# Two attention-and-experts layers on eight cores: the low queries of layer 2 by a fused VectorE operation from PSUM

## Chip, cores, metric

One Trainium2 chip, eight cores, one program on all of them. The batch of 16 sequences is split, two per core, and the cores exchange nothing. The metric is the device time of the slowest core, in microseconds.

## What is computed

Two layers on x of 16 x 128 x 128, in fp32. Each has self-attention, cross-attention to a context of the same shape, and a mixture of experts; 16 heads of 8 features. The core of the reference:

```python
def _L1_xattn_ref(x, encoder_output, tgt_mask, src_mask, ...):   # the second layer
    xn = rmsnorm(x, norm1_w)
    h = x + mha(xn, xn, xn, tgt_mask, sa_wq, sa_wk, sa_wv, sa_wo)
    hn = rmsnorm(h, norm2_w)
    h = h + mha(hn, encoder_output, encoder_output, src_mask, ca_wq, ca_wk, ca_wv, ca_wo)
    hn = rmsnorm(h, norm3_w)
    return h + moe_ffn(hn, gate_w, exp_w1, exp_w2, sh_w1, sh_w2)
# mha: q, k, v = projections; scores = q k^T / sqrt(8), masked with NEG; softmax; times v; projection
# moe_ffn: the two best of 8 experts by their gates, and a shared expert; silu
# the first layer: biases in its projections, no masks, layernorm after each addition, relu experts
```

## The kernel before

Each core has two batch elements (b = 0, 1) and four attention stages (st 0 and 1: self and cross of layer 1; st 2 and 3: of layer 2). Layer 1's experts come between st 1 and st 2, layer 2's at the end. Tiles are one sequence (128 tokens) wide, and the two elements are interleaved so that one's matrix work covers the other's vector work.

The order of all this is written out by hand in the string ORDER: some 640 pieces named `name.b.st` or `name.b.st.part`. Each engine's program goes through the string and issues the pieces that are its own, in that sequence; semaphores hold the data dependences. So moving a piece in ORDER moves it in its engine's queue alone, and what stands behind a waiting piece on an engine waits too.

A stage of one element runs so:

- `kproj` and `qproj` (PE) project keys and values, and the queries into the PSUM bank TB, its first 256 columns (two sets of heads, a = 0, 1).
- Keys and queries are split into a high part, rounded to the matmul's fp32r, and a low part, what the rounding left. `kh` (ACT) and `ab` (DVE) make the keys' parts, AB. `ka` (DVE, two tiles in st 0 and 2) and `kc` (POOL, the rest) multiply them by a column of 0 and 1 per head, into A (L780, L1065); `kb` (POOL) copies A's high part to KB (L1089).
- `qh` (ACT) copies the queries rounded into QH; `qa` (DVE, `queries_hi`, L795) multiplies QH by the parity columns QM (j = 0, 1) into QA. `qf` (ACT, L664 in layer 2) copies the same queries unrounded into QF. `ql` (POOL, `queries_lo`) subtracts, QL = QF - QH on the 64 rows of the low part (L1073), and multiplies QL by QM into QB (L1077).
- `s1` (PE, g = 0 to 3) makes the first scores, from QA and A, for the row maxima `mx` (DVE, L801). `nm` (DVE) makes the negative shift from four of them, `nt` (PE, L454) transposes it into TB's upper half, `sc` and `sd` (ACT, DVE) copy it into QB. `s2` (PE, L485, L487) makes the final scores, transposed, with the shift in them: QA with A, QB with KB. `ex` (ACT) takes the exponential, `av` (PE) multiplies by the values, with a column of ones for the sum.
- `ot0`, `ot1` (DVE, ACT) copy the result, `tk` (PE) transposes it, `nr` (DVE) divides (AN), `hb`, `at`, `op` (PE, ACT, PE) project it, `rs` (DVE) adds the residual and makes the moments, `pw` (POOL) the root, `yn` (DVE) normalises, `fm` (PE) transposes, `ns` (ACT) scales into XT, from which the next stage starts. `mz`, `cw` (st 2, 3) add what a wholly masked row needs.
- `w0` to `w3` (PE, L355) are fillers: matmuls on zeros whose result nobody reads.

The experts: `h` (PE), `hr` (ACT), `hs` (DVE, layer 2), `y` (PE), `ad` (DVE) per expert.

Before the change, `s1` with g = 0 waits for one count of qa, which comes when both halves of QA are done; `nt` with a = 0 waits for qf; `s2` with u = 0 waits for ql.

Of the kernel before, what the change touches and what calls it, by code (L numbers as in the profile page):

```python
# [97 lines left out]
nt.1.0.0 w2.1.0 s1.1.0.3 mx.1.0.2 hb.0.0 sc.1.0.0 sd.1.0.0 at.0.0 mx.1.0.3 w3.0.0 nm.1.0.1 op.0.0
s2.1.0.0 rs.0.0 pw.0.0 nt.1.0.1 sd.1.0.1 kh.0.1 ex.1.0.0 yn.0.0 ab.0.1 sc.1.0.1 s2.1.0.1 va.0.1
ex.1.0.1 av.1.0.0 s2.1.0.2 kc.0.1 fm.0.0 ns.0.0 s2.1.0.3 av.1.0.1 ot0.1.0 qproj.0.1 ex.1.0.2  # L100
ex.1.0.3 av.1.0.2 av.1.0.3 qh.0.1 ot1.1.0 kb.0.1 w1.0.1 tk0.1.0 tk1.1.0 qa.0.1 s1.0.1.0 s1.0.1.1
nr.1.0 s1.0.1.2 mx.0.1.0 hb.1.0 qf.0.1 mx.0.1.1 kproj.1.1 at.1.0 op.1.0 mx.0.1.2 nm.0.1.0
s1.0.1.3 w3.1.0 nt.0.1.0 w2.0.1 kh.1.1 rs.1.0 sd.0.1.0 ql.0.1 af.0.0 mx.0.1.3 pw.1.0 sc.0.1.0
s2.0.1.0 yn.1.0 fm.1.0 nm.0.1.1 s2.0.1.1 ab.1.1 nt.0.1.1 ex.0.1.0 ns.1.0 sc.0.1.1 ex.0.1.1
av.0.1.0 qproj.1.1 sd.0.1.1 s2.0.1.2 s2.0.1.3 va.1.1 qh.1.1 w1.1.1 qa.1.1 kc.1.1 s1.1.1.0
ex.0.1.2 mx.1.1.0 av.0.1.1 av.0.1.2 ot0.0.1 ex.0.1.3 av.0.1.3 s1.1.1.1 tk0.0.1 ot1.0.1 qf.1.1
mx.1.1.1 nm.1.1.0 tk1.0.1 kb.1.1 s1.1.1.2 nr.0.1 nt.1.1.0 ql.1.1 mx.1.1.2 w2.1.1 s1.1.1.3 hb.0.1
w3.0.1 sc.1.1.0 sd.1.1.0 mx.1.1.3 af.1.0 at.0.1 op.0.1 nm.1.1.1 s2.1.1.0 ex.1.1.0 nt.1.1.1 rs.0.1
s2.1.1.1 sc.1.1.1 sd.1.1.1 pw.0.1 ex.1.1.1 av.1.1.0 yn.0.1 s2.1.1.2 fm.0.1 s2.1.1.3 av.1.1.1
ns.0.1 h.0.0.0 ex.1.1.2 lg.0.0 ex.1.1.3 av.1.1.2 af.0.1 ib.0 av.1.1.3 h.0.0.1 rank.0.0 hr.0.0.0  # L110
ot1.1.1 ot0.1.1 h.0.0.2 le.0.0 y.0.0.0 gates.0.0 hr.0.0.1 gt.0.0 ad.0.0.0 tk0.1.1 tk1.1.1 gc.0.0
b2.0.0 xb.0.0 h.0.0.3 nr.1.1 hr.0.0.2 y.0.0.1 hb.1.1 ad.0.0.1 y.0.0.2 at.1.1 ad.0.0.2 op.1.1
hr.0.0.3 rs.1.1 pw.1.1 h.0.0.4 hr.0.0.4 y.0.0.3 h.0.0.5 hr.0.0.5 yn.1.1 fm.1.1 y.0.0.4 h.0.0.6
ad.0.0.3 af.1.1 masks.0 y.0.0.5 ns.1.1 ad.0.0.4 h.0.0.7 hr.0.0.6 hr.0.0.7 lg.1.0 rank.1.0
ad.0.0.5 h.1.0.0 y.0.0.6 le.1.0 hr.1.0.0 h.1.0.1 gates.1.0 y.0.0.7 gt.1.0 hr.1.0.1 gc.1.0 y.1.0.0
ad.0.0.6 ad.0.0.7 j1.0.0 pw.0.2 b2.1.0 h.1.0.2 ad.1.0.0 xb.1.0 y.1.0.1 h.1.0.3 j2.0.0 hr.1.0.2
pw.0.3 yn.0.2 ad.1.0.1 hr.1.0.3 y.1.0.2 fm.0.2 ns.0.2 h.1.0.4 hr.1.0.4 qproj.0.2 qh.0.2 kproj.0.2
h.1.0.5 kh.0.2 y.1.0.3 ad.1.0.2 qa.0.2 y.1.0.4 ab.0.2 h.1.0.6 ad.1.0.3 ka.0.2 hr.1.0.5 va.0.2
y.1.0.5 kc.0.2 ad.1.0.4 ad.1.0.5 s1.0.2.0 s1.0.2.1 mx.0.2.0 h.1.0.7 mx.0.2.1 nm.0.2.0 hr.1.0.6
s1.0.2.2 qf.0.2 s1.0.2.3 mx.0.2.2 nt.0.2.0 y.1.0.6 hr.1.0.7 y.1.0.7 mx.0.2.3 sd.0.2.0 nm.0.2.1  # L120
sc.0.2.0 ql.0.2 ad.1.0.6 nt.0.2.1 ad.1.0.7 kb.0.2 s2.0.2.0 sc.0.2.1 j1.1.0 pw.1.2 ex.0.2.0
# [6 lines left out]
s1.0.3.0 s1.0.3.1 sc.1.2.1 sd.1.2.1 s1.0.3.2 mx.0.3.0 mx.0.3.1 nm.0.3.0 kb.0.3 ql.0.3 mx.0.3.2
s2.1.2.2 s1.0.3.3 s2.1.2.3 nt.0.3.0 mx.0.3.3 mz.1.2 sd.0.3.0 ex.1.2.2 ex.1.2.3 av.1.2.1 nm.0.3.1
cw.1.2 av.1.2.2 av.1.2.3 sc.0.3.0 ot1.1.2 ot0.1.2 nt.0.3.1 s2.0.3.0 sc.0.3.1 tk0.1.2 tk1.1.2  # L130
s2.0.3.1 kproj.1.3 sd.0.3.1 ex.0.3.0 nr.1.2 hb.1.2 s2.0.3.2 ex.0.3.1 at.1.2 op.1.2 rs.1.2 kh.1.3
ex.0.3.2 pw.1.4 s2.0.3.3 mz.0.3 cw.0.3 yn.1.3 ex.0.3.3 av.0.3.0 av.0.3.1 av.0.3.2 ot0.0.3
av.0.3.3 fm.1.3 tk0.0.3 ot1.0.3 tk1.0.3 ns.1.3 qproj.1.3 ab.1.3 kc.1.3 nr.0.3 qh.1.3 qf.1.3
va.1.3 hb.0.3 at.0.3 op.0.3 qa.1.3 w1.1.3 s1.1.3.0 rs.0.3 pw.0.5 mx.1.3.0 yn.0.4 s1.1.3.1
s1.1.3.2 mx.1.3.1 fm.0.4 s1.1.3.3 kb.1.3 ns.0.4 nm.1.3.0 ql.1.3 lg.0.1 nt.1.3.0 h.0.1.0 mx.1.3.2
sc.1.3.0 mx.1.3.3 hr.0.1.0 sd.1.3.0 nm.1.3.1 h.0.1.1 s2.1.3.0 ex.1.3.0 nt.1.3.1 sc.1.3.1 s2.1.3.1
hs.0.1.0 h.0.1.2 rank.0.1 y.0.1.0 hr.0.1.1 sd.1.3.1 s2.1.3.2 le.0.1 ex.1.3.1 s2.1.3.3 mz.1.3
ad.0.1.0 ex.1.3.2 av.1.3.0 av.1.3.1 av.1.3.2 hs.0.1.1 gates.0.1 ex.1.3.3 hr.0.1.2 ot0.1.3
av.1.3.3 h.0.1.3 cw.1.3 hs.0.1.2 tk0.1.3 ot1.1.3 tk1.1.3 y.0.1.1 h.0.1.4 nr.1.3 hb.1.3 hr.0.1.3
# [1070 lines left out]
```

## Time and profile before

| | |
|---|---|
| Median of 3 runs | 153.91 us (153.0 to 154.57) |
| The profiled execution, its own time | 153.11 us |
| Its span on the slowest core, which the trace shows | 151.3 us |
| Spans of the eight cores | 150.0 to 151.3 us |
| Granted TensorE clock, all cores | 1.00 |
| Instructions | 3380 |

A row of the timeline gives the start, the time from the first start to the last end of the merged instructions, the engine, the line, the operation, output and input, the count, and in brackets the idle time before it with what ended that. Times count from the start of the span. In the views the matmuls' ends are modelled.

### The profile page before, as it was taken

The numbers are of one execution on the slowest core, as the hardware profiler recorded it, in microseconds if no ns is written. First come the engines' busy times: TensorE is split into PE (matmuls) and PEld (weight loads), VectorE is DVE, ScalarE is ACT, GpSimd is POOL, SyncE is SP. The second block draws the span as 40 slices with busy tenths as digits, with TensorE's granted clock in tenths as the row PEclk, the third lists the DMA queues.
The fourth block names the chain that finished last, engine by engine and source line by source line (L and its number), as shares of the span: only waits on it lengthen the run. The fifth ranks groups of instructions, "written<-read, shape, count | busy, mean of one in ns | idle before, by whom it ended". The sixth has DMA issues, their size and how long they took to land.

```text
span 151.3 us, 3380 instructions; the slowest of 8 cores (150.0 to 151.3 us)
## 1 busy us (share of the span) xinstructions
PE 140.6 (93%) x1202; PEld 116.1 (77%) x1202; DVE 103.1 (68%) x320; ACT 74.9 (49%) x209; POOL 50.0 (33%) x102
## 2 busy tenths in 40 slices
...
DMA packets 7088, 12.16 MB, mean 80 GB/s; under 512 B 920, under 2 KB 2080, under 8 KB 7072
## 3 DMA queue, kind: packets, MB, share of 16 engines
...
q14 instruction: 6, 0.05, 0.1%
...
## 4 chain that ended last, share of the span: by engine, by line
PE 75%; DVE 16%; issue 3%; DMA 2%; ACT 1%; POOL 1%; DVEq 0%; POOLq 0%
PE SC L545 21%; PE TB L565 10%; PE OB L565 9%; DVE MX L801 6%; PE SC L485 4%; PE SC L487 3%; PE OB L498 3%; PE SC L430 3%; DMA XF<-x_feat 2%; PE SC L355 2%; PE TB L512 2%; PE SC L498 2%; PE TB L406 2%; PE SC L482 1%; PE OB L526 1%
## 5 line engine op out<-in xcount | busy, mean ns | idle before, releaser
L680 ACT ACTIVATE PT<-SC 128x512 f32<-128x512 f32 x32 | 18.7, 597 | 10.3 <-PE SC L487 9.8
L1108 POOL TENSOR_TENSOR RD<-RE,EXPN 128x1 f32<-128x1 f32 x12 | 6.6, 551 | 50.2 <-DVE RE L874 25.3
L717 ACT ACTIVATE HT<-SC,CV 128x128 f32<-128x128 f32 x64 | 18.2, 367 | 9.5 <-PE SC L545 8.6
L485 PE MATMUL SC<-QA,A 128*128 128x256 f32 x64 | 20.6, 346 | 0.6 <-DVE QB L827 0.6
L722 ACT ACTIVATE HT<-SC 128x512 f32<-128x512 f32 x18 | 10.4, 597 | 17.0 <-PE SC L545 10.7
L545 PE MATMUL SC<-XT,W1b 128*128 128x128 f32 x144 | 18.4, 276 | 0.0
L801 DVE TENSOR_REDUCE MX<-SC 128x4 f32<-128x512 f32 x24 | 16.1, 686 | 2.8 <-PE SC L430 2.4
L545 PEld LDWEIGHTS SC<-XT,W1b 128*128 128x128 f32 x144 | 17.1, 192 | 0.2 <-issue 0.2
L545 PE MATMUL SC<-XT,W1a 128*128 128x128 f32 x128 | 17.2, 279 | 0.0
L988 DVE SCALAR_TENSOR_TENSOR HT<-HT,SC 128x512 f32<-128x512 f32 x18 | 12.1, 684 | 7.4 <-ACT HT L722 7.2
L487 PE MATMUL SC<-QB,KB 128*128 128x256 f32 x64 | 16.4, 281 | 0.0
L545 PEld LDWEIGHTS SC<-XT,W1a 128*128 128x128 f32 x128 | 15.5, 192 | 0.7 <-issue 0.4
L1065 POOL TENSOR_SCALAR A<-AB,CV 128x256 fp32r<-128x256 f32 x24 | 11.5, 493 | 13.8 <-DVE AB L769 9.7
L485 PEld LDWEIGHTS SC<-QA,A 128*128 128x128 f32 x64 | 12.4, 194 | 2.4 <-issue 1.5
L487 PEld LDWEIGHTS SC<-QB,KB 128*128 128x128 f32 x64 | 12.1, 190 | 0.4
L430 PE MATMUL SC<-A,QA 128*128 128x512 f32 x24 | 12.1, 536 | 0.2 <-issue 0.2
L1089 POOL TENSOR_SCALAR KB<-A 64x512 fp32r<-64x512 f32 x16 | 10.0, 622 | 2.4 <-DVE A L780 1.3
L565 PE MATMUL TB<-W2b,HT 128*128 128x128 f32 x80 | 10.6, 275 | 0.0
L795 DVE TENSOR_SCALAR QA<-QH,CV 128x256 fp32r<-128x256 f32 x16 | 7.2, 489 | 4.0 <-ACT QH L664 2.1
L565 PEld LDWEIGHTS TB<-W2b,HT 128*128 128x128 f32 x80 | 9.7, 192 | 0.0
L698 ACT ACTIVATE XT<-OB,CV 128x128 f32<-128x128 f32 x10 | 4.1, 406 | 9.7 <-PE OB L526 9.7
L565 PE MATMUL TB<-W2a,HT 128*128 128x128 f32 x64 | 8.5, 275 | 0.0
...
## 6 DMA issues: line engine op xcount, KB each, us to landing
...
```

The costliest lines, as they stand in the source:

```text
L430: pe.matmul(o[:], QA[b][:, a, j, :], A[b][:, a], start=st < 2, stop=True, skip_group_check=True).then_inc(s1[b], 1)
L485: pe.matmul(half, A[b][:, a, 2 * c2 + cc, :], QA[b][:, a], start=st < 2, stop=False, skip_group_check=True)
L487: i = pe.matmul(half, KB[b][:, a, 2 * c2 + cc, :], QB[b][:, a], start=False, stop=True, skip_group_check=True)
L545: i = pe.matmul(SC[x % 2][b][:, c * S:(c + 1) * S], W1[l][:, e, c * 128:(c + 1) * 128], XT[(1, 4)[l]][b][:], start=True, stop=True)
L565: i = pe.matmul(y_bank(b, x), HT[x % 2][b][:, c, :], W2[l][:, e, c, :], start=c == 0, stop=c == HC - 1, skip_group_check=True)
L680: act.activation(PT[b][:, u, :], s2_bank(b, u)[:], ACT.Exp, scale=SCALE).then_inc(ex[b], 1)
L717: i = act.activation(HT[x % 2][b][:, c, :], SC[x % 2][b][:, c * S:(c + 1) * S], ACT.Relu, bias=B1[:, e, c:c + 1])
L722: act.activation(HT[x % 2][b][:].rearrange("p c t -> p (c t)"), SC[x % 2][b][:], ACT.Tanh, scale=0.5).then_inc(th[b], 1)
L801: dve.tensor_reduce(MX[b][:, a, j, :], s1_bank(b, g)[:].rearrange("p (c k) -> p c k", c=CS), AX.X, ALU.max).then_inc(mx[b], 1)
L988: dve.scalar_tensor_tensor(HT[x % 2][b][:].rearrange("p c t -> p (c t)"), HT[x % 2][b][:].rearrange("p c t -> p (c t)"), 1.0, SC[x % 2][b] ...
L1065: i = pool.tensor_scalar(A[b][:, :, c, :], AB[b][:], col(CM + c), 1.0, ALU.mult, ALU.mult)
L1089: pool.tensor_scalar(KB[b][0:HALF, h].rearrange("p c t -> p (c t)"), A[b][hi_rows(h), h].rearrange("p c t -> p (c t)"), 1.0, 1.0, ALU.mult ...
```

## The change

In layer 2 (st 2 and 3) there is no QF and no QL any more. `ql` becomes a piece of DVE: for each parity j one scalar_tensor_tensor that reads the queries from PSUM, multiplies by the parity column and subtracts QA, into QB. It waits for qp (the projection) and for both halves of QA. In layer 1 `qf` and `ql` stay as they were.

`qa` now counts each half of QA by itself, in all four stages; `s1` waits for the first half with g = 0 and for the second with g = 1. `mz`, which overwrites TB's first columns, waits for ql. The transposition `nt` waits for qf in layer 1 alone.

ORDER is written anew: the four `qf` pieces of layer 2 are gone, one filler `w1.1.2` is added, and many pieces have moved. The core of the diff, with the parts of ORDER that matter below:

```diff
 ORDER = """
-kproj.0.0 kh.0.0 va.0.0 ab.0.0 qproj.0.0 kproj.1.0 qh.0.0 ka.0.0 kc.0.0 qf.0.0 w0.0.0 qa.0.0
-w1.0.0 s1.0.0.0 kb.0.0 kh.1.0 s1.0.0.1 ab.1.0 mx.0.0.0 mx.0.0.1 qproj.1.0 s1.0.0.2 nm.0.0.0
...
-nr.0.2 qproj.1.2 kh.1.2 va.1.2 kproj.0.3 ab.1.2 qh.1.2 kc.1.2 kh.0.3 hb.0.2 at.0.2 op.0.2 qf.1.2
-qa.1.2 ka.1.2 rs.0.2 s1.1.2.0 mx.1.2.0 s1.1.2.1 s1.1.2.2 ql.1.2 s1.1.2.3 pw.0.4 mx.1.2.1 yn.0.3
...
+kproj.0.0 qproj.0.0 kh.0.0 ab.0.0 qh.0.0 qproj.1.0 va.0.0 qa.0.0 kproj.1.0 w0.0.0 qf.0.0 kc.0.0
+ka.0.0 w1.0.0 kh.1.0 ab.1.0 kb.0.0 ql.0.0 s1.0.0.0 s1.0.0.1 mx.0.0.0 mx.0.0.1 s1.0.0.2 nm.0.0.0
...
+qproj.1.2 qh.1.2 kproj.1.2 nr.0.2 hb.0.2 va.1.2 kproj.0.3 qa.1.2 kh.1.2 ab.1.2 ka.1.2 at.0.2
+ql.1.2 op.0.2 kc.1.2 kh.0.3 w1.1.2 s1.1.2.0 rs.0.2 s1.1.2.1 mx.1.2.0 pw.0.4 mx.1.2.1 s1.1.2.2
+yn.0.3 kb.1.2 nm.1.2.0 fm.0.3 mx.1.2.2 ab.0.3 ns.0.3 nt.1.2.0 s1.1.2.3 qproj.0.3 sd.1.2.0
...
 """
...
-                    pe.wait_ge(qa[b], st + 1)
+                    pe.wait_ge(qa[b], 2 * st + 1)
...
+                if g == 1:
+
+                    pe.wait_ge(qa[b], 2 * st + 2)
...
+                pe.wait_ge(ql[b], st + 1)
                 pe.matmul(TB[b][:, 0:H * VW], MZ[:, st % 2, b, :],
...
-                    pe.wait_ge(qf[b], st + 1)
+                    if st < 2:
+                        pe.wait_ge(qf[b], st + 1)
...
             def queries_hi(b, st):
                 dve.wait_ge(qh[b], st + 1)
                 for j in range(JS):
-                    i = dve.tensor_scalar(QA[b][:, :, j, :], QH[b][:], col(QM + j), None, ALU.mult)
-                i.then_inc(qa[b], 1)
+                    dve.tensor_scalar(QA[b][:, :, j, :], QH[b][:], col(QM + j), None, ALU.mult)\
+                        .then_inc(qa[b], 1)
+
+            def queries_lo(b, st):
+
+                dve.wait_ge(qp[b], st + 1)
+                dve.wait_ge(qa[b], 2 * st + 2)
+                for j in range(JS):
+                    i = dve.scalar_tensor_tensor(
+                        QB[b][0:HALF, :, j, :], TB[b][0:HALF, 0:2 * S].rearrange("p (a t) -> p a t", a=2),
+                        CV[0:HALF, QM + j:QM + j + 1], QA[b][0:HALF, :, j, :], ALU.mult, ALU.subtract)
+                i.then_inc(ql[b], 1)
...
+                elif name == "ql" and of[0] >= 2:
+                    queries_lo(b, *of)
...
-                elif name == "ql":
+                elif name == "ql" and of[0] < 2:
                     queries_lo(b, *of)
```

What moves on each engine, in the places that matter (before, then after):

- PE, start: `kproj.0.0 qproj.0.0 kproj.1.0 w0 w1 s1.0.0.0 s1.0.0.1 qproj.1.0 s1.0.0.2`; then `kproj.0.0 qproj.0.0 qproj.1.0 kproj.1.0 w0 w1 s1.0.0.0 s1.0.0.1 s1.0.0.2`.
- DVE, 1.0: `nm.1.0.0 nr.0.0 mx.1.0.2 sd.1.0.0`; then `nm.1.0.0 mx.1.0.2 nr.0.0 sd.1.0.0`.
- PE, 1.1: `s2.0.1.2 s2.0.1.3 w1.1.1 s1.1.1.0 av.0.1.1 av.0.1.2 av.0.1.3 s1.1.1.1`; then `s2.0.1.2 w1.1.1 s1.1.1.0 s2.0.1.3 s1.1.1.1 av.0.1.1 av.0.1.2 av.0.1.3`.
- DVE, 1.2: `va.1.2 ab.1.2 qa.1.2 ka.1.2 rs.0.2 mx.1.2.0`; then `va.1.2 qa.1.2 ab.1.2 ka.1.2 ql.1.2 rs.0.2 mx.1.2.0`.
- DVE, 1.2 and 0.3: `mx.1.2.3 qa.0.3 va.0.3 nm.1.2.1 sd.1.2.1 mx.0.3.0`; then `mx.1.2.3 nm.1.2.1 va.0.3 qa.0.3 sd.1.2.1 ql.0.3 mx.0.3.0`.
- DVE, 0.3: `mx.0.3.2 mx.0.3.3 sd.0.3.0 nm.0.3.1 cw.1.2 ot0.1.2 sd.0.3.1`; then `mx.0.3.2 sd.0.3.0 cw.1.2 ot0.1.2 mx.0.3.3 nm.0.3.1 nr.1.2 sd.0.3.1 va.1.3`.
- DVE, 1.3: `nr.0.3 va.1.3 qa.1.3 rs.0.3`; then `nr.0.3 qa.1.3 ql.1.3 rs.0.3`.
- DVE: the masks for layer 2 (`masks.0`) move from among the additions of layer 1's experts to ahead of the first `rank`.

## Rows read from the trace of the kernel before

**Rows 1.** The page: span, and part 1, busy time and share of each engine.
```profile
span 151.3 us, 3380 instructions; the slowest of 8 cores (150.0 to 151.3 us)
PE 140.6 (93%) x1202; PEld 116.1 (77%) x1202; DVE 103.1 (68%) x320; ACT 74.9 (49%) x209; POOL 50.0 (33%) x102
```
**Rows 2.** Windows: length, busy PE, PEld, DVE, ACT, POOL (instructions), clock, DMA share, GB/s.
```profile
43.00:66.00 23.00, 23.00 (x216) 22.06 (x209) 13.67 (x60) 14.87 (x54) 2.67 (x6) 1.00 0.05 17
...
84.00:88.00 4.00, 2.14 (x17) 1.71 (x16) 3.82 (x11) 1.91 (x7) 2.10 (x4) 1.00 0.00 0
88.00:94.00 6.00, 4.98 (x32) 2.85 (x31) 5.79 (x17) 2.47 (x6) 4.93 (x10) 1.00 0.01 1
```
**Rows 3.** Timeline of PE: its three large waits for DVE.
```profile
37.78 0.33 PE L454 MATMUL TB<-CV,NM 128*128 128x128 f32 x1 [0.71 <-DVE NM L809]
...
87.84 0.39 PE L429 MATMUL SC<-MA,IDB 128*128 128x512 bf16 x1 [1.20 <-DVE A L780]
...
94.19 0.33 PE L454 MATMUL TB<-CV,NM 128*128 128x128 f32 x1 [0.41 <-DVE NM L813]
```
**Rows 4.** Groups by line and form: busy us, mean ns | idle before, releaser.
```profile
L833 DVE COPY OT<-OB 128x256 f32<-128x256 f32 x8 | 3.3, 418 | 1.0 <-PE OB L498 1.0
...
L790 DVE COPY VA<-SC 128x128 f32<-128x128 f32 x8 | 2.3, 284 | 0.1
...
L765 DVE SCALAR_TENSOR_TENSOR AB<-SC,CV,AB 64x128 fp32r<-64x128 f32 x8 | 2.8, 350 | 0.2
...
L1077 POOL TENSOR_SCALAR QB<-QL,CV 64x256 fp32r<-64x256 f32 x16 | 7.6, 479 | 0.8
...
L1073 POOL TENSOR_TENSOR QL<-QF,QH 64x256 f32<-64x256 f32 x8 | 5.8, 727 | 4.5 <-ACT QF L664 2.3 <-ACT QF L661 1.9
...
L664 ACT ACTIVATE QF<-TB 128x256 f32<-128x256 f32 x4 | 1.5, 384 | 0.0
```
**Rows 5.** Timeline of DVE and POOL in layer 2: head-masked keys, low queries, QA.
```profile
71.38 0.91 DVE L780 TENSOR_SCALAR A<-AB,CV 128x256 fp32r<-128x256 f32 x2
...
86.50 1.29 DVE L780 TENSOR_SCALAR A<-AB,CV 128x256 fp32r<-128x256 f32 x2
86.88 0.75 POOL L1073 TENSOR_TENSOR QL<-QF,QH 64x256 f32<-64x256 f32 x1
...
92.45 1.10 DVE L795 TENSOR_SCALAR QA<-QH,CV 128x256 fp32r<-128x256 f32 x2
```
**Rows 6.** Timeline, layer 2: what stands behind the places of ql.
```profile
87.81 0.29 DVE L891 TENSOR_TENSOR X<-OB,X 128x128 f32<-128x128 f32 x1
...
88.55 1.28 DVE L801 TENSOR_REDUCE MX<-SC 128x4 f32<-128x512 f32 x2
...
93.67 0.46 DVE L813 TENSOR_SCALAR NM<-MX,MF 128x8 fp32r<-128x8 f32 x1
...
94.99 1.29 DVE L801 TENSOR_REDUCE MX<-SC 128x4 f32<-128x512 f32 x2
...
98.23 0.23 DVE L813 TENSOR_SCALAR NM<-MX,MF 128x8 fp32r<-128x8 f32 x1
...
100.14 0.38 PE L482 MATMUL SC<-MA,IDB 128*128 128x512 bf16 x1
```
**Rows 7.** Timeline of DVE: the residual of 0.3.
```profile
107.75 0.29 DVE L891 TENSOR_TENSOR X<-OB,X 128x128 f32<-128x128 f32 x1 [0.30 <-PE OB L521]
```
**Rows 8.** Timeline of PE, start: query projections of element 0, then element 1.
```profile
5.44 1.06 PE L406 MATMUL TB<-XF,WA 128*128 128x128 f32 x4
...
9.59 0.60 PE L406 MATMUL TB<-XF,WA 128*128 128x128 f32 x4
```
**Rows 9.** Timeline, layer 1: AN of 0.0, its transposition, NM of 1.1.
```profile
18.16 0.29 DVE L857 TENSOR_TENSOR AN<-TB,RS 128x128 f32<-128x128 f32 x1
...
18.85 0.27 PE L517 MATMUL OB<-CV,AN 128*128 128x128 f32 x1
...
37.03 0.69 DVE L809 TENSOR_SCALAR NM<-MX 128x8 fp32r<-128x8 f32 x1
```

More of the change, by code:

```diff
@@ L98 @@
[L98 to L121, printed above, removed]
@@ L128 @@
[L128 to L139, printed above, removed]
@@ new lines @@
+s2.0.0.2 s2.0.0.3 ex.0.0.2 qa.1.0 s1.1.0.0 mx.1.0.0 av.0.0.1 ex.0.0.3 av.0.0.2 ot0.0.0 av.0.0.3
+s1.1.0.1 ot1.0.0 s1.1.0.2 x0.0 tk0.0.0 mx.1.0.1 nm.1.0.0 ql.1.0 tk1.0.0 mx.1.0.2 kproj.0.1
+nt.1.0.0 w2.1.0 s1.1.0.3 nr.0.0 sd.1.0.0 sc.1.0.0 hb.0.0 mx.1.0.3 w3.0.0 nm.1.0.1 at.0.0 kb.1.0
+op.0.0 rs.0.0 kh.0.1 s2.1.0.0 nt.1.0.1 sd.1.0.1 ex.1.0.0 s2.1.0.1 av.1.0.0 pw.0.0 sc.1.0.1 va.0.1
+s2.1.0.2 yn.0.0 fm.0.0 ex.1.0.1 ns.0.0 s2.1.0.3 av.1.0.1 qproj.0.1 ex.1.0.2 ex.1.0.3 qh.0.1
+ab.0.1 av.1.0.2 av.1.0.3 kc.0.1 ot0.1.0 w1.0.1 af.0.0 ot1.1.0 qa.0.1 tk0.1.0 tk1.1.0 s1.0.1.0
@@ new lines @@
+qf.0.1 s1.0.1.1 kproj.1.1 nr.1.0 hb.1.0 mx.0.1.0 mx.0.1.1 s1.0.1.2 mx.0.1.2 at.1.0 nm.0.1.0
+op.1.0 nt.0.1.0 ql.0.1 rs.1.0 sc.0.1.0 kh.1.1 w2.0.1 sd.0.1.0 kb.0.1 s1.0.1.3 w3.1.0 s2.0.1.0
+pw.1.0 mx.0.1.3 yn.1.0 fm.1.0 ns.1.0 s2.0.1.1 nm.0.1.1 nt.0.1.1 ab.1.1 kc.1.1 va.1.1 qproj.1.1
+sd.0.1.1 ex.0.1.0 sc.0.1.1 af.1.0 qh.1.1 av.0.1.0 qa.1.1 ex.0.1.1 s2.0.1.2 w1.1.1 s1.1.1.0
+mx.1.1.0 ex.0.1.2 s2.0.1.3 s1.1.1.1 av.0.1.1 mx.1.1.1 qf.1.1 ql.1.1 ot0.0.1 av.0.1.2 kb.1.1
+ex.0.1.3 av.0.1.3 nm.1.1.0 s1.1.1.2 tk0.0.1 ot1.0.1 tk1.0.1 nt.1.1.0 ib.0 mx.1.1.2 nr.0.1 w2.1.1
@@ new lines @@
+sd.1.1.0 s1.1.1.3 hb.0.1 sc.1.1.0 w3.0.1 at.0.1 mx.1.1.3 op.0.1 nm.1.1.1 s2.1.1.0 nt.1.1.1 rs.0.1
+sd.1.1.1 pw.0.1 ex.1.1.0 s2.1.1.1 sc.1.1.1 ex.1.1.1 yn.0.1 av.1.1.0 s2.1.1.2 fm.0.1 s2.1.1.3
+ns.0.1 av.1.1.1 ex.1.1.2 af.0.1 ex.1.1.3 masks.0 h.0.0.0 lg.0.0 rank.0.0 h.0.0.1 av.1.1.2
+hr.0.0.0 av.1.1.3 ot0.1.1 ot1.1.1 le.0.0 h.0.0.2 hr.0.0.1 y.0.0.0 gates.0.0 gt.0.0 tk0.1.1 gc.0.0
+tk1.1.1 b2.0.0 ad.0.0.0 hr.0.0.2 xb.0.0 h.0.0.3 nr.1.1 y.0.0.1 hb.1.1 ad.0.0.1 at.1.1 y.0.0.2
+op.1.1 h.0.0.4 hr.0.0.3 rs.1.1 y.0.0.3 h.0.0.5 pw.1.1 yn.1.1 ad.0.0.2 hr.0.0.4 fm.1.1 ad.0.0.3
```

49 lines of the change are left out of this document (33 added, 16 removed).

## The prediction

> **What bounds the kernel now.** I read the page first, for the whole span. PE is busy for 140.6 of 151.3 us, VectorE (DVE) for 103.1, ScalarE (ACT) for 74.9, GpSimd (POOL) for 50.0 [rows 1]. That average hides stages with different limits, so the second view is the windows. In the first expert layer (43 to 66 us) PE is busy for all 23.0 us: nothing on another engine can shorten that stretch. In layer 2's attention it is the other way round: from 84 to 88 us PE works 2.14 of 4.00 us while DVE works 3.82, and from 88 to 94 us DVE works 5.79 of 6.00 us [rows 2]. There DVE's queue sets the pace, and that is where the change puts new DVE work.
>
> The third view is the timeline of PE, read for its idle time. The three large waits are for DVE: 0.71 us at 37.78 for a shift NM of layer 1, 1.20 us at 87.84 for the head-masked keys A, 0.41 us at 94.19 for another NM [rows 3]. Each is followed by scores, so a later DVE is a later PE.
>
> **Prices.** The operation to come reads 64 x 256 fp32 from PSUM and 64 x 256 from SBUF, with a scalar per partition. The trace has none of that shape. The nearest: a copy of 256 elements out of PSUM takes 418 ns, one of 128 elements 284 ns, and the same form of operation (PSUM, column scalar, second tensor) at 128 elements takes 350 ns [rows 4]. 128 more elements cost 418 - 284 = 134 ns, so 350 + 134 = 484 ns. The lower bound is the plain copy, 418; the upper is two halves of 350, 700. I take 0.48: 0.96 us for the pair of one stage and element, 3.84 us for the four pairs (bounds 3.3 and 5.6).
>
> The Trainium skill (VectorE: DVE Perf Modes, section on the TRN2 errata) has VectorE's PSUM-to-SBUF cost as 120 cycles plus one per element at 0.96 GHz; for 256 elements that gives an estimate of 0.39 us, and four pairs would be 3.1 us instead of 3.84. The copy measured 418 ns where that table has 392, so the measurement decides.
>
> Removed, per stage and element: the copy QF on ACT, 384 ns, and on POOL one subtraction of 727 ns and two products of 479 ns, 1.69 us [rows 4]. None of it is awaited by PE in the trace's large waits, so taking it away gives time only where it slowed something. It did slow DVE: the pair of A operations took 0.91 us at 71.38, but 1.29 us at 86.50, where QL started on POOL at 86.88 [rows 5]. So 0.38 us comes back there.
>
> **Layer 2, place by place.** (Pieces are named as in the order; 1.2 is element 1, stage 2.)
>
> ql.1.2 stands between ka.1.2 and rs.0.2. DVE's queue behind it gets later by 0.96 - 0.38 = 0.58 us: the residual X now at 87.81, the two MX at 88.55 [rows 6] and the normalisation behind them. PE's scores themselves can start as today, when A is there, but they are then short of a consumer, and PE waits about 0.6 us longer in front of fm.0.3. The added filler w1.1.2 (three matmuls) falls into the wait of 1.20 us [rows 3] and costs nothing; without that wait it would cost what its three matmuls take.
>
> Then the new order pays back. NM of 1.2 starts at 93.67 [rows 6], behind QA of 0.3 (1.10 us for two [rows 5]) and a VA copy (0.28 [rows 4]). Now it goes ahead of both: 93.67 + 0.58 - 1.10 - 0.28 = 92.87, ahead of PE's need, and the wait of 0.41 goes. VA and the first half of QA follow: 92.87 + 0.46 + 0.28 + 0.55 = 94.2, with gaps 94.3 to 94.4. The scores of 0.3, which now wait for that half alone, start there, at 0.0 to 0.1 behind today. So the first pair is almost free.
>
> ql.0.3 stands in front of the MX of 0.3. The other half of QA ends near 94.9, the shift copy near 95.2, ql at 96.15: MX at 96.15 instead of 94.99 [rows 6], 1.16 late. PE has two scores of element 1 and its values to do meanwhile. But NM of 0.3, now at 98.23, also falls behind two operations moved ahead of it (cw.1.2 and ot0.1.2; at most 0.42 each, by the copy [rows 4]): 98.23 + 1.16 + 0.84 = 100.23, ends 0.23 later, and its transposition comes just before the second scores of 0.3, which start at 100.14 today [rows 6]. They start at 100.55 to 100.6: **+0.4 us** that nothing pays back.
>
> ql.1.3 stands in front of rs.0.3. A VA copy left that stretch (0.28), so X at 107.75 is pushed by 0.68, of which DVE's idle 0.30 in front of it [rows 7] takes up some: +0.38 us on the normalisation that the last expert layer waits for. PE is never idle from there on, so it stays. ql.0.2 falls into the expert layer, where PE is saturated: 0, and 0.96 if DVE were late there. Layer 2: **+0.78** (bounds: -0.4, when both places find cover and only A's relief counts; +2.5, when three pairs are paid in full, 2.88 - 0.38).
>
> **The rest of the order.** qproj.1.0 moves from behind the first scores to ahead of kproj.1.0. Four such matmuls took 1.06 us at 5.44 and 0.60 at 9.59 [rows 8]; the fillers that used to run in that slow stretch are pushed into the fast one, so I charge the difference, +0.46 (bounds 0 and 1.06). In 1.0, an MX (0.64, half of 1.28 [rows 6]) moves ahead of nr.0.0. AN ends at 18.45 and PE takes it at 18.85 [rows 9]: 0.40 of slack, +0.24 (bounds 0 and 0.64). In 1.1, PE takes two scores ahead of the remaining second scores and values of 0.1, and qa counts each half: MX, and NM behind it, can come earlier than 37.03, and the wait of 0.71 goes: -0.71 (bounds 0, and 1.17 if NM's 0.69 also falls to 0.23, as at 98.23 [rows 3, 6, 9]). The masks move into DVE's idle time before the first experts: 0, as the experts keep PE full. Layer 1: 0.46 + 0.24 - 0.71 = -0.01.
>
> **Sum.** +0.78 - 0.01 = +0.77 us. The profiled execution took 153.11 us (span 151.3 and 1.8 around it), so it would take 153.9. The three runs have a median of 153.91, 0.8 above that execution, so I forecast the median at 153.9 + 0.77 = **154.7 us**; alone, this case spans 153.5 to 155.7. One per cent, about what a measurement of this kernel can tell from no change, is 1.54 us: the borders are 152.4 and 155.4.
>
> **Rivals.**
>
> *Faster: the relief outweighs the load.* POOL's work slowed DVE not only in A: NM took 0.46 us at 93.67 against 0.23 at 98.23 [rows 6]. If the queue from 84 to 94 us becomes shorter in spite of ql, the waits of 1.20 and 0.41 and A's 0.38 all go: 153.9 + 0.70 (start and nr.0.0) - 0.71 - 1.99 = 151.9. It decides where MX of 1.2 starts: at or before 88.55. Against it: 0.96 is more than any relief that the rows show. The Trainium skill (GPSIMD Engine Reference, Specifications) says that GpSimd shares its SBUF interfaces with VectorE and contends with its two-port modes and with two SBUF inputs. By that rule A, QA and NM all profit, and the trace agrees for A, 0.91 against 1.29.
>
> *Slower: ql is on the path in full.* From 88 to 94 us DVE has 0.21 us free. If NM, moved forward, does not catch up and the first scores of 0.3 start after 94.9 rather than at 94.4, three pairs are paid: 153.9 - 0.01 + 2.88 - 0.38 = 156.4. For it: rows 2. Against it: the order moves QA behind NM just there.
>
> *Slower: PE loses speed in the longer wait.* PE would stand about 1.5 us in front of fm.0.3; today it stood 1.20 us with the granted clock at 1.00 after it [rows 2, 3]. If the work from 88 to 94 us (4.98 us) ran as slowly as the matmuls at 5.44, up to 4 us would be added, more than half behind DVE's own waits: 154.7 + 1.5 = 156.2.
>
> *No effect:* what moves off ACT and POOL was not awaited, and DVE finds cover everywhere: 153.9, inside the forecast's span.
>
> **Chances.** The forecast with "no effect" 0.52, relief 0.23, full load 0.20, lost speed 0.05. Of relief's outcomes 0.18 lie under 152.4; of full load 0.17 and of the forecast 0.05 above 155.4, with lost speed 0.27. So faster 0.18, same 0.55, slower 0.27. Leaving out the outer half of relief (0.11) and of the slower cases (0.09), the range is 151.9 to 156.5.
>
> **What would show it.** Each new pair at 0.93 to 1.0 us. The A pair of 1.2 at 0.9. MX of 1.2 starting 0.6 after its scores allow, a PE wait of over 1 us in front of fm.0.3. No wait for the second NM of 1.2. MX of 0.3 about 1.2 later than today against the scores of 1.2, and the first expert of layer 2's last stage 0.8 later against the end of the first layer. The gap at 37.78 gone, the first scores 0.4 to 0.5 later. If the pairs take 0.7 each, or if PE shows no wait in front of fm.0.3, the prediction is wrong in its main step.

## The result and the profile after

The changed kernel takes 154.86 us (median of 20 runs) where the kernel before, run beside it, takes 153.4: the ratio is 1.0079, 95% interval 1.0052 to 1.0105. That is 1.2 us more, and less than the one per cent that the prediction drew as its border. The ratios here and below leave out executions that took over 1.5% more than the kernel's fastest, or in which the cores of one die ran longer at a lower clock.

The page of the kernel after, its span and part 1 [rows 1]. The profiled execution's slowest core was core 4, whose first scores came about 2 us later than on the others; all other readings are from core 5 (span 151.9 us), as in the kernel before.

```profile
span 153.8 us, 3379 instructions; the slowest of 8 cores (151.2 to 153.8 us)
PE 142.7 (93%) x1205; PEld 117.0 (76%) x1205; DVE 107.7 (70%) x328; ACT 74.0 (48%) x205; POOL 43.9 (29%) x90
```

The work went where the change says: DVE has 4.6 us more, POOL 6.1 us less, ACT 0.9 less. The windows of core 5, set to the same places as [rows 2] (the second half of layer 2 begins 0.92 us earlier here: the transposition fm.1.2 starts at 82.01 us, at 82.93 before):

```profile
42.00:65.00 23.00, 23.00 (x215) 21.97 (x208) 13.11 (x59) 14.64 (x53) 2.95 (x6) 1.00 0.02 7
83.10:87.10 4.00, 3.29 (x20) 2.04 (x19) 3.72 (x12) 1.52 (x6) 1.11 (x2) 1.00 0.00 0
87.10:93.10 6.00, 4.27 (x25) 2.86 (x23) 5.75 (x17) 1.62 (x4) 3.55 (x7) 1.00 0.01 3
```

DVE is as full as before in both stretches (3.72 of 4.00, 5.75 of 6.00). PE's waits, from its timeline on core 5 [rows 3, 6]:

```profile
36.66 0.27 PE L459 MATMUL TB<-CV,NM 128*128 128x128 f32 x1
...
82.01 0.33 PE L531 MATMUL OB<-CV,YN 128*128 128x128 f32 x1
...
86.80 0.38 PE L432 MATMUL SC<-MA,IDB 128*128 128x512 bf16 x1 [0.44 <-DVE A L785]
...
89.43 0.33 PE L531 MATMUL OB<-CV,YN 128*128 128x128 f32 x1 [1.09 <-DVE YN L935]
...
93.00 0.27 PE L459 MATMUL TB<-CV,NM 128*128 128x128 f32 x1
...
94.10 0.38 PE L432 MATMUL SC<-MA,IDB 128*128 128x512 bf16 x1 [0.49 <-DVE QA L800]
...
100.06 0.38 PE L487 MATMUL SC<-MA,IDB 128*128 128x512 bf16 x1
...
110.58 0.33 PE L531 MATMUL OB<-CV,YN 128*128 128x128 f32 x1 [0.78 <-DVE YN L935]
```

The wait for NM of layer 1 is gone, that for A fell from 1.20 to 0.44 us, that for the second NM of 1.2 is gone. Much longer are those in front of fm.0.3, 1.09 us (0.17 before), and of fm.0.4, 0.78 (0.20 before); new is 0.49 in front of the scores of 0.3, for QA. What stands on DVE and POOL behind these waits (timeline, core 5, [rows 5, 6, 7, 9]):

```profile
35.99 0.18 DVE L824 TENSOR_SCALAR NM<-MX 128x8 fp32r<-128x8 f32 x1
...
85.52 0.84 DVE L785 TENSOR_SCALAR A<-AB,CV 128x256 fp32r<-128x256 f32 x2
86.40 0.87 DVE L808 SCALAR_TENSOR_TENSOR QB<-TB,CV,QA 64x256 fp32r<-64x256 f32 x2
87.19 0.27 DVE L906 TENSOR_TENSOR X<-OB,X 128x128 f32<-128x128 f32 x1
...
89.29 0.65 DVE L828 TENSOR_SCALAR NM<-MX,MF 128x8 fp32r<-128x8 f32 x1
...
92.23 0.49 DVE L828 TENSOR_SCALAR NM<-MX,MF 128x8 fp32r<-128x8 f32 x1
92.76 0.42 DVE L835 TENSOR_SCALAR CA<-NM 128x16 f32<-128x16 f32 x1
...
93.29 1.41 DVE L800 TENSOR_SCALAR QA<-QH,CV 128x256 fp32r<-128x256 f32 x2
...
95.06 0.87 DVE L808 SCALAR_TENSOR_TENSOR QB<-TB,CV,QA 64x256 fp32r<-64x256 f32 x2
95.85 1.27 DVE L816 TENSOR_REDUCE MX<-SC 128x4 f32<-128x512 f32 x2
...
109.88 0.64 DVE L935 TENSOR_SCALAR YN<-X,RD 128x128 f32<-128x128 f32 x1
...
88.60 1.31 POOL L1106 TENSOR_SCALAR KB<-A 64x512 fp32r<-64x512 f32 x2
...
91.31 1.84 POOL L1082 TENSOR_SCALAR A<-AB,CV 128x256 fp32r<-128x256 f32 x4 [1.39 <-issue]
93.24 1.31 POOL L1106 TENSOR_SCALAR KB<-A 64x512 fp32r<-64x512 f32 x2
...
109.83 1.31 POOL L1106 TENSOR_SCALAR KB<-A 64x512 fp32r<-64x512 f32 x2
```

A fused pair takes 0.87 us. But the eye should rest on four other operations, which nobody changed: NM 0.65 us instead of 0.23 [rows 6], CA 0.42 (0.17 before), the query pair 1.41 (1.10 before [rows 5]), YN 0.64 (0.42 before). Each runs beside a GpSimd operation out of SBUF: the key copy KB, or the split of the keys A.

The same stretches in the profiled executions, between starts on PE, the last one to PE's end (median of the eight cores, us; of f3 the three cores whose clock was 1.00 throughout):

| kernel | kproj.0.1 to first expert | first expert to fm.1.2 | to fm.0.3 | to fm.1.3 | to fm.0.4 | rest |
|---|---|---|---|---|---|---|
| before | 25.63 | 39.80 | 7.14 | 14.37 | 5.52 | 38.95 |
| after | 24.73 | 39.90 | 7.42 | 15.05 | 6.11 | 38.96 |
| e1 layer 1 order | 24.73 | 39.90 | 7.15 | 14.36 | 5.52 | 38.96 |
| e2 layer 2 only | 25.34 | 39.79 | 7.43 | 15.04 | 6.10 | 38.96 |
| e3 order alone | 24.73 | 39.90 | 7.66 | 14.56 | 5.52 | 38.96 |
| e4 operation alone | 25.34 | 40.03 | 7.48 | 14.69 | 6.22 | 38.96 |
| f1 short ql | 24.73 | 39.89 | 6.98 | 14.98 | 5.58 | 38.96 |
| f2 short KB | 24.73 | 39.89 | 7.43 | 14.04 | 5.76 | 38.95 |
| f3 short KB, before | 25.63 | 39.80 | 7.15 | 14.12 | 5.39 | 38.96 |
| f4 double ql | 24.82 | 39.89 | 8.21 | 15.78 | 6.89 | 39.77 |
| g3 KB later | 24.73 | 39.89 | 7.42 | 14.46 | 6.10 | 38.96 |
| g1 KB on ScalarE | 24.74 | 39.89 | 7.42 | 13.91 | 5.74 | 38.96 |
| g2 parts joined | 24.73 | 39.90 | 10.65 | 14.21 | 5.62 | 38.96 |
| g4 g1, old start | 24.74 | 39.89 | 7.42 | 13.92 | 5.74 | 38.96 |

Layer 2 lost 0.28 + 0.68 + 0.59 = 1.55 us in three places, one behind each of ql.1.2, ql.0.3 and ql.1.3, and 0.10 ahead of them. The stretch of layer 1 won 0.90, and its start, 12.85 us to 13.34 from the first key projection to kproj.0.1, lost 0.49. Together 1.55 + 0.10 - 0.90 + 0.49 = 1.24, near the 1.2 us of the ratio. That they agree so well is in part luck. The 0.49 is that of one execution; over all runs a core with a clock above 0.99 took 150.7 us in the kernel before (median of 488 cores, in the 101 runs beside the experiments) and 151.5 in the kernel after (135 cores, 19 runs), 0.8 more, and the other terms alone make 0.75. The rest of the 1.2 us, which goes by the slowest core, was not taken apart.

### The profile page after: what moved, and what is told of

It reads as the page before. It is cut to its first block, busy times and chain, and to the rows that moved or that the text cites. A ratio compares the mean times of both kernels' runs of the same rounds, so it can differ in the third digit from the quotient of the medians.

```text
span 153.8 us, 3379 instructions; the slowest of 8 cores (151.2 to 153.8 us)
## 1 busy us (share of the span) xinstructions
PE 142.7 (93%) x1205; PEld 117.0 (76%) x1205; DVE 107.7 (70%) x328; ACT 74.0 (48%) x205; POOL 43.9 (29%) x90
## 4 chain that ended last, share of the span: by engine, by line
PE 74%; DVE 18%; issue 3%; DMA 2%; ACT 1%; POOL 0%; SPq 0%; DVEq 0%
PE SC L550 21%; PE TB L570 10%; PE OB L570 9%; DVE MX L816 6%; PE SC L490 4%; PE SC L492 4%; PE OB L503 3%; PE TB L406 3%; PE SC L503 3%; DMA WA<-att_w 2%; PE TB L517 2%; PE SC L487 2%; DVE QA L800 2%; PE SC L433 2%; PE SC L355 2%
## 5 line engine op out<-in xcount | busy, mean ns | idle before, releaser
L1020 DVE SCALAR_TENSOR_TENSOR X<-TB,G,X 128x128 f32<-128x128 f32 x16 | 5.6, 348 | 5.3 <-PE TB L570 5.2
L676 ACT ACTIVATE QB<-TB 32x128 fp32r<-32x128 f32 x16 | 4.3, 269 | 9.8 <-PE TB L459 9.6
```

## The experiments

The edits are abridged; an expectation's ratio is to the kernel before.

**Which part of the change costs.** Four kernels take it apart. e1 has the new order on every engine up to layer 1's experts and the halves of QA counted one by one, with the old order and the old low queries behind.

```
  order up to the experts: after's;  order of layer 2: before's
- elif name == "ql" and of[0] >= 2: queries_lo(b, *of)      (VectorE)
+ elif name == "ql": queries_lo(b, *of)                     (GpSimd, with QF on ScalarE)
```

> The new order up to the first layer's experts, with qa counted by halves; from there on the old order, and the low queries of layer 2 on ACT and POOL as before. Theory 'queue' (layer 2's DVE queue carries the whole loss, and layer 1's new order gains on its own): the changed kernel's trace gives -0.66 us from the first scores to the first expert, so 0.5 to 0.8 us faster than before (ratio 0.995 to 0.997). Theory 'noise of the start' (the gain in layer 1 is a matter of when the inputs land): within 0.2 us of before. This version would be faster than both kernels by the first theory.

Measured: 0.9975 (0.9938 to 1.0012), a gain of 0.4 us where 0.5 to 0.8 were expected, and one that the interval does not tell from none. By the stretches layer 1's gain is there in full (24.73 us) and layer 2 is as before.

e2 is its complement: the old order up to the experts, the new layer 2 with the fused operation.

```
  order up to the experts: before's;  order of layer 2: after's
```

> The old order up to the first layer's experts, from there on the new order with the fused low queries. Theory 'queue': layer 2's loss stands alone, +1.6 us from the first masked scores to the last experts in the changed kernel's trace, so 1.4 to 1.8 us slower than before (ratio 1.009 to 1.012). Theory 'noise of the start': as the whole change, 1.2 us slower (1.008).

Measured: 1.0063 (1.0029 to 1.0097), under the 1.009 to 1.012 that were expected; by the stretches layer 2 is as in the kernel after to 0.01 us. The loss is layer 2's. Counting QA's halves one by one is worth 0.29 us in layer 1 by itself (25.34 against 25.63).

e3 and e4 part layer 2 into order and operation.

```
e3: after's order;   qf and ql of layer 2 back on ScalarE and GpSimd
e4: before's order;  qf of layer 2 gone, ql fused: ql.1.2 behind rs.0.2, ql.0.3 behind sd.1.2.1,
    ql.1.3 behind rs.0.3
```

> The whole new order, but the low queries of layer 2 stay on ACT (QF) and POOL (QL, QB), with the four qf pieces put back and POOL's layer 2 sequence as before. Theory 'queue': without the pairs in DVE's queue, MX of 1.2 and of 0.3 and the residual of 0.3 are no later than before, and NM ahead of QA still helps: 0.5 to 1.2 us faster than before (0.992 to 0.997). Rival 'order' (the moved pieces themselves and their collisions with KB on POOL make layer 2 slower): still 0.3 to 1.0 us slower than before.

> The old order, with qa counted by halves and the fused low queries; ql of 1.2 and of 1.3 stand behind the residual rs instead of ahead of it, ql of 0.3 behind the shift copy as in the changed kernel, ql of 0.2 ahead of MX. Theory 'queue': 0.79 us each in front of MX of 1.2 (less 0.45 that A gets back), of 0.3 and of 1.3, of which the last two are paid: 0.8 to 1.8 us slower than before (1.005 to 1.012). Rival 'order': the op costs nothing where POOL is relieved, within 0.4 us of before.

Measured: 1.0021 (0.9986 to 1.0055) for the order, 1.0072 (1.0037 to 1.0108) for the operation. In layer 2's three stretches the order alone costs 0.71 us and the operation in the old order 1.36. e4 also loses 0.23 us ahead of fm.1.2, where it has ql.0.2 in front of MX. So the operation is free in neither order, and the new order does not pay it back; e3 missed its first theory, which had the order gain 0.5 to 1.2 us. The parts do not add up to the whole (0.71 + 1.36 = 2.07 against 1.55): in e3 GpSimd still has QL, which the kernel after has not. Why an order alone costs 0.52 us in front of fm.0.3 is seen on DVE and POOL of e3, core 5:

```profile
86.32 0.82 DVE L867 SCALAR_TENSOR_TENSOR SQ<-X 128x128 f32<-128x128 f32 x1
...
88.56 0.65 DVE L924 TENSOR_SCALAR YN<-X,RD 128x128 f32<-128x128 f32 x1
...
86.27 0.72 POOL L1077 TENSOR_TENSOR QL<-QF,QH 64x256 f32<-64x256 f32 x1
...
88.51 1.31 POOL L1093 TENSOR_SCALAR KB<-A 64x512 fp32r<-64x512 f32 x2
```

SQ takes 0.82 us beside QL instead of 0.29, YN 0.65 beside KB instead of 0.28. This gave the next theory, which f2 and g3 put to the test: the change only moved DVE's collisions with GpSimd from A to operations that stand nearer to PE.

**Length of the operation or collisions.** f1 keeps every place and wait and shortens the fused operation; f2 keeps it and shortens KB; f3 shortens KB in the kernel before; f4 does each fused pair twice.

```
f1: - QB[b][0:HALF, :, j, :], TB[b][0:HALF, 0:2 * S]...   + QB[b][0:HALF, 0, j, 0:4], TB[b][0:HALF, 0:4]
f2, f3: KB columns in layer 2:  - 512   + 8
f4: - for j in range(JS):   + for B, j in ((QX, 0), (QX, 1), (QB, 0), (QB, 1)):
```

> The changed kernel, in which each of the fused operations of layer 2 works on 64 x 4 elements instead of 64 x 256: order, waits and the released ScalarE and GpSimd stay, only the length of the operation goes (the low queries of layer 2 are then not computed). Theory 1, the length of the pairs is what costs: each pair shrinks from 0.87 us to about 0.3 (two short operations, the stretch from fm.0.3 to fm.1.3 and that from fm.1.3 to fm.0.4 fall from 15.05 and 6.11 to about 14.5 and 5.6, first expert of layer 1 to the end from 107.4 to 106.2 us, and the whole to about 153.6 us, ratio to the kernel before 1.000. Theory 2, the order of the pieces costs and the operation only fills idle time: the three stretches of layer 2 stay within 0.1 of the changed kernel, ratio 1.008. Theory 3, POOL's relief is worth much once the pair is free: ratio under 0.995.

> The changed kernel, in which the key copies KB on GpSimd work on 64 x 8 elements instead of 64 x 512 in layer 2 (the second set of keys there is then stale): what remains of GpSimd's work beside VectorE's queue is the split of the keys alone. If the sharing of GpSimd and VectorE has only moved from the head-masked keys to the shift (0.65 us at 89.29), the query pair (1.41 us at 93.29) and the normalisation YN (0.64 us at 109.88), these fall to about 0.25, 1.0 and 0.4 us, and of the 1.0 us saved 0.6 to 1.0 reach the end: ratio to the kernel before about 1.002. If the sharing is beside the path, the three operations become shorter but the ratio stays at 1.008.

> The same cut in the kernel before: GpSimd keeps its low queries there, the copies KB work on 64 x 8 elements in layer 2. If sharing costs the same in both kernels (the shift 0.46 us at 93.67, the query pair 1.10 us at 92.45), the gain is 0.2 to 0.5 us, ratio 0.997 to 0.999. If the cost came only with the new places, there is none: ratio 1.000. If the gain is as large as in the changed kernel (0.6 us or more), the sharing with KB explains nothing of the difference between the two kernels.

> The changed kernel with every pair of fused operations of layer 2 done twice (the first time into a buffer that nobody reads): 0.87 us more on VectorE at four places. If each pair in front of rs or MX lies on the path in full, as in the rival of full load, the three stretches of layer 2 grow by 0.87 us each and the whole by 2.6 us, ratio to the kernel before 1.025. If the first pair is paid back by the waiting of PE in front of the scores of 0.3, as the prediction had it, 1.7 us: ratio 1.019. If VectorE has cover, under 1 us: ratio 1.014 or less. The pair of 0.2, within the expert layer, costs nothing in each of the cases.

Measured: f1 1.0002 (0.9961 to 1.0043), f2 0.9971 (0.9933 to 1.0008), f3 0.9983 (0.9948 to 1.0019), f4 1.0362 (1.0309 to 1.0414). Taking the copies away gains 1.1% in the kernel after and 0.2% in the kernel before, which the interval does not tell from nothing; by the stretches it is 1.35 and 0.37 us. The operations became as short as the theory has it, the query pair shorter (0.60 instead of 1.0), and the gain is larger than expected (DVE of f2, core 5):

```profile
88.54 0.22 DVE L828 TENSOR_SCALAR NM<-MX,MF 128x8 fp32r<-128x8 f32 x1
...
92.13 0.60 DVE L800 TENSOR_SCALAR QA<-QH,CV 128x256 fp32r<-128x256 f32 x2
...
108.13 0.28 DVE L935 TENSOR_SCALAR YN<-X,RD 128x128 f32<-128x128 f32 x1
```

Without KB the three stretches of the kernel after take 7.43 + 14.04 + 5.76 = 27.23 us; those of the kernel before, on the three cores of f3 whose clock was 1.00 throughout (0, 2 and 5 have 7.15, 14.11 to 14.13 and 5.39 to 5.40), 26.7. So without KB the change costs 0.6 us (the fused operations, and NM and CA beside the split of the keys, which stay long in f2), against 1.55 with it: the other 1.0 us is the price of the coincidences with KB, new ones less old ones.

f1 is the other half. The three stretches take 27.54 us, 1.04 less than in the kernel after. So the shares overlap: the copies alone and the length of the pairs alone are each worth 1.0 us, and added they would be more than the 1.55 that was lost. The first and third stretch fall by 0.44 and 0.53, about as much as one pair shrank (0.87 to 0.34, so 0.53); the middle one by 0.07 alone. The shorter pair also lets YN meet less of the copy (0.46 us instead of 0.64), so not all of the 0.53 is the pair's own. In the middle PE's scores of 0.3 still wait 0.49 us for the query pair, which still takes 1.41 (PE and DVE of f1, core 5):

```profile
93.15 0.38 PE L432 MATMUL SC<-MA,IDB 128*128 128x512 bf16 x1 [0.49 <-DVE QA L800]
...
92.34 1.41 DVE L800 TENSOR_SCALAR QA<-QH,CV 128x256 fp32r<-128x256 f32 x2
```

A longer pair does cost there: in f4 the three stretches grow by 0.79, 0.73 and 0.78 us, on the two cores with a clock of 1.00 in all three as on the others. f4 missed on the far side of all its cases, as PE's clock fell on top: the mean granted clock was 0.978 to 0.989 on seven cores, and four of them took 39.4 us from the first expert of layer 2 to PE's end, instead of 37.8.

**The coincidence itself.** f2 takes work away; g3 only moves it. GpSimd waits for both halves of QA before KB of 0.3.

```
  pool.wait_ge(kc[b], st + 1)
+ if (b, st) == (0, 3):
+     pool.wait_ge(qa[b], 2 * st + 2)
```

> The changed kernel with one more wait on GpSimd: the key copy KB of 0.3 starts only behind both halves of QA of 0.3. No work is taken away; the copy merely no longer runs beside the query pair of 1.41 us. If running beside it is the cause, the pair falls to 0.60 us, the stretch from fm.0.3 to fm.1.3 falls from 15.05 us by 0.6 to 0.8 (unless KB now slows the fused pair or MX as much), and the ratio to the kernel before is about 1.003. If the pair is slow for another reason (its place, the wait for QH), or if the sum of VectorE's work decides, the stretch stays at 15.0 and the ratio at 1.008.

Measured: the middle stretch falls from 15.05 to 14.46 us on the six cores with full clock, as expected; the pair falls to 0.60, and the fused pair beside KB stays at 0.87 (DVE and POOL of g3, core 5):

```profile
93.75 0.60 DVE L800 TENSOR_SCALAR QA<-QH,CV 128x256 fp32r<-128x256 f32 x2
...
94.72 0.87 DVE L808 SCALAR_TENSOR_TENSOR QB<-TB,CV,QA 64x256 fp32r<-64x256 f32 x2
...
94.52 1.31 POOL L1108 TENSOR_SCALAR KB<-A 64x512 fp32r<-64x512 f32 x2 [0.90 <-DVE QA L800]
```

This is the clean test: same instructions, one of them later, 0.6 us. Over all runs, too, a core with a clock above 0.99 took 150.9 us where it took 151.5 in the kernel after. The ratio, 1.0064 (1.0035 to 1.0093), moved less, and 1.003 was expected: the slowest core decides it, and in 11 of 12 runs some core was at 152.0 us or above. In the profiled execution that was one of the two cores whose clock fell, on which the stretch took 15.8 us. Why the slowest core won less than the median one is not shown beyond that.

g1 does the three key copies on ScalarE, which idles there.

```
- elif name == "kb": keys_again(b, *of)            (GpSimd: 1.2, 0.3, 1.3)
+ elif name == "kb": keys_again_act(b, *of)        (ScalarE: activation Copy, 64x512, two per stage)
  order: kb.1.2 behind kh.0.3, kb.0.3 behind ex.1.2.1, kb.1.3 behind at.0.3
```

> The changed kernel with the key copies KB of 1.2, 0.3 and 1.3 on ScalarE, in places where it idles (84.9 to 89.8, 94.5 to 96.6 and 107.3 to 110.9 us), instead of on GpSimd; everything is computed. If it is GpSimd's use of SBUF beside VectorE that costs, the three slow operations become as short as with the small copies (0.25, 0.60, 0.3 us), layer 2 takes about 106.1 us from the first expert to the end, the ratio to the kernel before is 0.996 to 0.999. If any copy of that size beside VectorE slows it, the ratio stays above 1.005.

Measured: the stretches are those of f2 or shorter (13.91 and 5.74), with everything computed; the copies take 1.27 us on ScalarE, and the fused pair beside the one of 0.3 keeps its 0.87 (ACT and DVE of g1, core 5):

```profile
93.23 1.27 ACT L688 ACTIVATE KB<-A 64x512 fp32r<-64x512 f32 x2
...
92.11 0.60 DVE L811 TENSOR_SCALAR QA<-QH,CV 128x256 fp32r<-128x256 f32 x2
```

Its profiled execution took 152.24 us with all cores between 149.4 and 150.3. Yet the ratio is 1.0003 (0.9961 to 1.0046), between the two cases that were expected. The median span of a core is 150.1 us against 150.8 in the kernel before, but the time is that of the slowest core, and in 8 of 11 runs one or more cores were at 152.0 or above, about 2 us behind the rest.

g2 joined what seemed best: layer 1 as in e1, the old layer 2 with the filler w1.1.2, KB on ScalarE.

> The version that the runs so far point to: the new order as far as layer 1's experts with the halves of QA awaited one by one, the kernel before's order in layer 2 with the low queries on ScalarE and GpSimd as before, the filler w1.1.2 in front of the scores of 1.2, and the key copies KB of 1.2, 0.3 and 1.3 on ScalarE. Everything is computed. If the gains add (0.6 us of layer 1, 0.38 us that the small copies gave in the kernel before), the ratio is about 0.994. If GpSimd's low queries only move up into the place of the copies and slow the same operations, it stays at 0.9975. If the longer waiting of PE costs granted clock in layer 2, as on three cores of the run with the layer 1 order alone, the ratio is about 1.000.

Measured: 1.019 (1.0135 to 1.0244). A miss with a plain cause: behind kh.0.3 ScalarE's queue of the old order still holds at.0.2, so AT waited for the keys. PE and the windows of g2, core 0:

```profile
88.06 0.80 PE L525 MATMUL OB<-WA,AT 128*128 128x128 f32 x2 [3.50 <-ACT AT L704]
```

```profile
86.00:88.00 2.00, 0.00 (x0) 0.00 (x0) 0.39 (x2) 1.53 (x4) 0.00 (x0) 0.65 0.01 4
88.00:90.00 2.00, 1.94 (x7) 1.05 (x7) 0.75 (x4) 0.28 (x2) 1.48 (x3) 0.50 0.00 0
```

PE stood 3.50 us, and the granted clock was 0.50 behind it. On two of the eight cores it stayed at 1.00 all the same; they took 9.21 us to fm.0.3, against 7.15 in e1, so the wait is a loss by itself.

g4 is g1 with the start of the kernel before (qproj.1.0 behind the first scores, and va, ab, ka, qa on DVE).

> The changed kernel with the key copies KB of 1.2, 0.3 and 1.3 on ScalarE as in the run before, and with the start of the kernel before: up to the first two scores of the first element each engine takes the order that it had (qproj.1.0 behind these scores, va, ab, ka, qa on VectorE); everything is computed. If the new start costs what the prediction charged (0.46 us) or what the landmarks show (0.33 us from the first scores to the first second scores), a core's span falls from 150.1 (median over cores and runs with KB on ScalarE) to 149.7 us, and fewer cores start 2 us late (11 of 88 with the new start, 8 of 184 in the kernel before on the same chip): the ratio to the kernel before is then about 0.993. If the new start costs nothing, span and ratio stay at 150.1 us and 1.000, late cores as often as before.

Measured: 0.9985 (0.9947 to 1.0023); the median core has 150.0 us, and in 6 of 12 runs a core is at 152.0 or above. That is the second of the expected cases: 0.993 lies outside the interval, and the median core won 0.1 us and not 0.4. So the old start gives back little, and cores are late with either start. Why one core of eight is late is left open; it decides whether g1 and g4 beat the kernel before. No version that computes everything beat the kernel before beyond its interval; e1 came nearest (0.9975).

## Why the prediction was right and where it failed

**The total** was near: +0.77 us was forecast, 1.2 measured. That is in part luck. Layer 2 was to lose 0.78 us and its three stretches lost 1.55; the stretch of layer 1 was to gain 0.47 and gained 0.90. The two misses point in opposite directions. In layer 2 one step of the sum failed.

**The pair** took 0.87 us, not 0.96 (one operation 0.471 us on average, so nearer to the lower bound, 0.418); 0.79 from its start to the next operation's. Each extra pair cost 0.73 to 0.79 us in f4, so a longer pair is paid at all three places; but a shorter one won nothing at the middle place (0.07 us in f1), where QA beside KB is what PE waits for.

**ql.1.2.** X was to be 0.58 us later; it is 0.30 later (87.19 + 0.92 against 87.81). The relief of A came as named (1.29 to 0.84 us), so that the pair cost 0.79 - 0.45 = 0.34 there. PE's wait in front of fm.0.3 was there, 1.09 us, and the stretch lost 0.28, not 0.6.

**"Then the new order pays back"** is the step that failed. The scores of 0.3 were to start 0.0 to 0.1 us behind; they started at 94.10, 0.67 us behind (94.10 + 0.92 against 94.35 before). NM did go ahead and its wait did go. But NM started at 93.15 (92.23 + 0.92), not at 92.87; the sum left CA out, which went ahead too (0.42 us), and it priced the first half of QA at 0.55, which took 0.71. On the clock of before (0.92 us added to the times of after) QA moved from 92.45 to 94.21 us and KB of 0.3 from 93.49 to 94.16, so that the pair that had ended about where KB began now ran beside all of it: 1.41 us. (In the kernel before it ran beside the split of the keys, 1.10 us.) KB in the kernel before, POOL of core 5:

```profile
93.49 1.32 POOL L1089 TENSOR_SCALAR KB<-A 64x512 fp32r<-64x512 f32 x2
```

g3 gives back 0.6 of the loss by moving KB alone. The prediction followed DVE's queue past every piece, but did not place GpSimd's copies against it; it had the collision for A only, as a gain.

**"+0.4 us that nothing pays back" at s2.0.3.1.** It came 0.84 us late (100.06 + 0.92 against 100.14 [rows 6]), 0.28 of it from the stretch ahead and most of the rest for that reason. Without KB the stretch is as short as in the kernel before without KB (14.04 and 14.1): the term would then be nothing.

**ql.1.3**, +0.38, was the right mechanism and size (5.76 against 5.39 without KB, +0.37); YN beside KB (0.64 us) added the rest of the 0.59.

**Layer 1.** The wait of 0.71 went. NM fell from 0.69 to 0.18 us as well, which stood in the prediction as a bound: with nr.0.0's +0.24 the bound is -0.93, the stretch gained 0.90, the term taken was -0.47. The start was charged +0.46 and lost 0.49 in the profile; but kernels with the old start had 12.85 to 13.76 us there, those with the new one 13.00 to 13.73, and g4 won 0.1 us by the old one, so this term is not settled.

**The rivals.** Full load had layer 2 at 2.88 - 0.38 = 2.5 us, and it lost 1.55. "Relief outweighs" had the mechanism that decided the matter, collisions with GpSimd, and the wrong sign: the change took A's away (1.29 to 0.84 us) and brought or lengthened others (NM at 89.29 0.65 us, QA 1.10 to 1.41). The NM of 0.46 us at 93.67 that it names ran beside KB, which began at 93.49 and which the change leaves on GpSimd.

"PE loses speed in the longer wait" had a chance of 0.05. In the profiled execution of the kernel after it did not happen, but g3 shows it in that place: on two cores the clock fell a little over 2 us behind the wait for fm.0.3, and the stretch took 1.3 us more, near the 1.5 that the rival had. In the old order of layer 2 it happens behind the wait for A. On a core of e1 where A's wait is the kernel before's, 1.20 us (PE and windows, core 2), the scores behind it took 0.99 us instead of 0.58:

```profile
86.82 0.61 PE L432 MATMUL SC<-MA,IDB 128*128 128x512 bf16 x1 [1.20 <-DVE A L784]
86.87 0.99 PE L433 MATMUL SC<-A,QA 128*128 128x512 f32 x1
```

```profile
84.00:88.00 4.00, 2.14 (x11) 1.19 (x9) 3.53 (x12) 1.32 (x5) 3.11 (x6) 0.83 0.00 0
88.00:92.00 4.00, 3.56 (x15) 2.05 (x15) 3.70 (x9) 0.89 (x3) 2.31 (x5) 0.74 0.01 2
```

The kernel before shows a mean granted clock of 0.99 or less on 40% of its cores (320 of 808, over 101 runs beside the experiments), the kernel after on 11% (17 of 152, over 19). The two other kernels that keep the wait of 1.20 us for A have 42% (e1) and 38% (f3); those in which it is 0.44 us, with the filler in front of it, or 0.73, without it (e4), have 0 to 11%, but for f4 and g2, where PE waits 1.9 and 3.5 us in another place. So the change made the fall rarer, most likely by the shorter wait for A. The length of a wait does not decide alone: e3 has one of 1.32 us in front of fm.0.3, and 8%. A core with the fallen clock took 151.2 us in the kernel before, against the 150.7 of the others.
